# A transformer layer on eight cores: attention probabilities as matmul weights, padded bias rows, and the causal edge added by a matmul

### Which function is being tuned?

```python
xn = layernorm(x)                                   # x: (8, 2048, 2048)
# attention: E=2048, H=16 heads, KVH=4, D=128, HG=12 heads with a bias, R=32, SYM=4
q = rope(rms_norm((xn @ Wq.T) by head, q_norm_w))   # k the same, 4 key heads
v = (xn @ Wv.T) by head
Rq, Rk = (xn @ Wrq.T), (xn @ Wrk.T)                 # 12 heads x 32
bias = einsum('bhsr,bhtr->bhst', Rq, Rk)
sym = bias[:, :SYM]
bias[:, :SYM] = (sym + sym.transpose(0, 1, 3, 2)) * 0.5
bias = bias * graph_scale[None, :, None, None]      # heads 12 to 15: none
scores = where(causal, q @ k.T / sqrt(128) + bias, min)
attn = softmax(scores)
x = x + (attn @ v) @ Wo.T + (gelu(xn @ W0.T + bias0) @ W1.T + bias1)   # 8192 hidden
```

### What was edited?

Five parts. (1) The probabilities of a unit become the stationary operand (the weights), 128 queries at a time, and the values with a column of ones are the moving one (129 columns), so output and denominator come from the same matmul, with the queries on the partitions. VectorE divides, TensorE transposes the result back in a score slot, VectorE copies it out; the logarithm and exponential of the denominators on ScalarE are gone. (2) The factors of the bias go through DRAM into blocks of 128 rows, in which rows of other heads are zero, so that the bias is one matmul of 128 rows for all of heads 0 to 11; heads 0 to 3 have both of their products in it. (3) The causal edge is a matmul of the identity with a triangle of -30000, on top of the scores, in place of GpSimd's multiplication. (4) The prologue stages through six blocks, and its transposes, keys and values have another order and other banks. (5) The weighting of a unit comes three units after its scores (two before), and the next head's query matmuls are spread with a period of ten units (nine before), the sums of squares two units behind the squares (one before).

```diff
-LAG = 2
+LAG = 3
-        FILLER[9 * _c + 1 + _i] = [(_c, _ec + _k) for _k in range(_n)]
+        FILLER[10 * _c + _i] = [(_c, _ec + _k) for _k in range(_n)]
-SQUARE_AT = {9 * c + 7: c for c in range(4)}
-SUMSQ_AT = {9 * c + 8: c for c in range(4)}
+SQUARE_AT = {10 * c + 6: c for c in range(4)}
+SUMSQ_AT = {10 * c + 8: c for c in range(4)}
+TURN_AT = [l + LAG + 3 for l in LAST]
...
+    place = [n % 6 if n < NP1 else n % 3 for n in range(len(fills))]
+    def acc(i, j):
+        return bank(ACC[i % 2], j * 129, 129) if j < 3 else bank(ACC3, 0, 129)
...
+    def wait_slot(e, x):
+        n = slot_no[x]
+        if n >= 3:
+            kind, i = slot_order[n - 3]
+            if kind == "u":
+                e.wait_ge(s_exp, i + 1)
+            else:
+                e.wait_ge(s_aT, i + 1)
...
         def score(h, ui):
             mm = e.matmul(out, col(KT + g * S + tt * 128, 128),
-                          col(QT + (h % 2) * S + q0, 512 - off), start=True, stop=(h >= HG))
+                          col(QT + (h % 2) * S + q0, 512 - off), start=True,
+                          stop=(h >= HG and tt < 4 * sc))
             if h < HG:
-                rk, rq = RSK + g * S, RSQ + g * S
-                mm = e.matmul(out, ar[jo:jo + 32, rk + tt * 128:rk + tt * 128 + 128],
-                              ar[jo:jo + 32, rq + q0:rq + q0 + 512 - off],
-                              start=False, stop=(h >= SYM), tile_position=(jo, 0))
-                if h < SYM:
-                    mm = e.matmul(out, ar[jo:jo + 32, rq + tt * 128:rq + tt * 128 + 128],
-                                  ar[jo:jo + 32, rk + q0:rk + q0 + 512 - off],
-                                  start=False, stop=True, tile_position=(jo, 0))
+                m = j // 2 if g == 0 else (g + 1) % 2
+                mm = e.matmul(out, col(PAD + j * S + tt * 128, 128),
+                              col(MOV + m * S + q0, 512 - off), start=False, stop=(tt < 4 * sc))
+            if tt >= 4 * sc:
+                mm = e.matmul(bank(SB[slot_no[("u", u)] % 3], off, 128), identS[:, :], triS[:, :],
+                              start=False, stop=True)
             mm.then_inc(s_qk, 1)
...
         def weighted(u):
-            p = col(PB + (u % 8) * 512 + off, 512 - off)
-            e.matmul(bank(AVB[i % 2], off, 512 - off), col(VO + tt * 512 + g * 128, 128), p,
-                     start=(tt == 0), stop=last)
-            e.matmul(bank(DENB, off, 512 - off), onesS[:, :], p, start=(tt == 0),
-                     stop=last).then_inc(s_den, 1)
+            v = VO + tt * VT + g * 130
+            for j in range(shift(sc, tt) // 128, 4):
+                p = PB + (u % 8) * 512 + j * 128
+                mm = e.matmul(acc(i, j), col(p, 128), col(v, 129), start=(tt == 0 and j in (0, 3)),
+                              stop=(j >= 2 and tt == 4 * sc + j))
+            mm.then_inc(s_av, 1)
+
+        def turned(i):
+            wait_slot(e, ("t", i))
+            e.wait_ge(s_on, i + 1)
+            b = SB[slot_no[("t", i)] % 3]
+            for j in range(4):
+                mm = e.matmul(bank(b, j * 128, 128), tmpb((i % 2) * 256 + j * 64, 128), identS[:, :],
+                              start=True, stop=True)
+            mm.then_inc(s_tn, 1)
...
+        def outputs(i):
+            e.wait_ge(s_av, h * NU + LAST[sc] + 1)
+            k = (i % 2) * 4
+            a3 = bank(ACC[i % 2], 0, 387).rearrange("p (j d) -> p j d", d=129)
+            e.reciprocal(rcS[:, k + 3:k + 4], acc(i, 3)[:, 128:129]).then_inc(s_rc, 1)
+            e.reciprocal(rcS[:, k:k + 3], a3[:, :, 128:129].rearrange("p j d -> p (j d)")
+                         ).then_inc(s_rc, 1)
+            for j in (3, 0, 1, 2):
+                ts = e.tensor_scalar(tmpb((i % 2) * 256 + j * 64, 128), acc(i, j)[:, 0:128],
+                                     rcS[:, k + j:k + j + 1], None, ALU.mult)
+            ts.then_inc(s_on, 1)
         def attended(i):
-            e.tensor_tensor(dst, bank(AVB[i % 2]), tmp[:, 512 + (i % 2) * 512:1024 + (i % 2) * 512],
-                            ALU.mult).then_inc(s_aT, 1)
+            e.tensor_copy(dst, bank(SB[slot_no[("t", i)] % 3])).then_inc(s_aT, 1)
...
     def prog_gpsimd(e):
-                    e.tensor_tensor(p, p, triS[:, :], ALU.mult).then_inc(s_msk, 1)
...
-    base["tri"] = np.triu(np.ones((128, 128), f32)).astype(BFD)
+    base["tri"] = (np.tril(np.ones((128, 128), f32), -1) * f32(-30000.0)).astype(BFD)
```

More of the change, by code:

```diff
@@ L34, with score_slots @@
     for _i, _n in enumerate((3, 3, 3, 3, 2, 2)):
-        FILLER[9 * _c + 1 + _i] = [(_c, _ec + _k) for _k in range(_n)]
+        FILLER[10 * _c + _i] = [(_c, _ec + _k) for _k in range(_n)]
         _ec += _n
-SQUARE_AT = {9 * c + 7: c for c in range(4)}
-SUMSQ_AT = {9 * c + 8: c for c in range(4)}
-RMSLN_AT = {9 * c + 8: c for c in range(4)}
-RMSEXP_AT = {9 * c + 9: c for c in range(4)}
-PACED = False
+SQUARE_AT = {10 * c + 6: c for c in range(4)}
+SUMSQ_AT = {10 * c + 8: c for c in range(4)}
+RMS_AT = {10 * c + 9: c for c in range(4)}
+TURN_AT = [l + LAG + 3 for l in LAST]
 def shift(sc, tt):
     return max(0, 128 * (tt - 4 * sc))
+def score_slots():
+    order = []
+    for step in range(H * NU + LAG + 4):
+        if step < H * NU:
+            order.append(("u", step))
+        for h in range(H):
+            for sc in range(4):
+                if h * NU + TURN_AT[sc] == step:
+                    order.append(("t", h * 4 + sc))
+    return order, {x: n for n, x in enumerate(order)}
 def build():
@@ L137, in build @@
     s_gs = sem("s_gs")
-    s_fill = [sem("s_fill%d" % i) for i in range(3)]
+    s_fill = [sem("s_fill%d" % i) for i in range(6)]
     s_cons = sem("s_cons")
@@ L168, in build @@
     s_exp = sem("s_exp")
[L169 to L172, removed]
+    s_av = sem("s_av")
+    s_rc = sem("s_rc")
+    s_bf = sem("s_bf")
+    s_on = sem("s_on")
+    s_tn = sem("s_tn")
+    s_rsp = [sem("s_rsp0"), sem("s_rsp1")]
+    s_pz = sem("s_pz")
+    s_ones = sem("s_ones")
+    s_pad = [sem("s_pad%d" % i) for i in range(4)]
+    s_mov = [sem("s_mov0"), sem("s_mov1")]
     s_aT = sem("s_aT")
@@ L199, in build, with stage @@
     fill_no = {f: n for n, f in enumerate(fills)}
+    place = [n % 6 if n < NP1 else n % 3 for n in range(len(fills))]
+    turn = [place[:n].count(place[n]) for n in range(len(fills))]
+    before = [max([m for m in range(n) if place[m] == place[n]], default=None)
+              for n in range(len(fills))]
+    def stage(n):
+        p = place[n]
+        return stg[:, p * 2048:(p + 1) * 2048] if p < 3 else colf(PAD + (p - 3) * 4096, 2048)
     ring = [f for f in fills if f[0] in ("rq", "rk", "wq", "wo", "w0", "w1")]
@@ L239, in fill @@
             n = fill_no[f]
-            if n >= 3:
-                e.wait_ge(s_cons, n - 2)
+            if before[n] is not None:
+                e.wait_ge(s_cons, before[n] + 1)
             src = {"x": lambda: d_x[f[1] * 128:(f[1] + 1) * 128, :],
@@ L249, in fill @@
                    }[f[0]]()
-            o = (n % 3) * 2048
-            e.dma_start(stg[:, o:o + 2048], src).then_inc(s_fill[n % 3], 16)
+            e.dma_start(stage(n), src).then_inc(s_fill[place[n]], 16)
         nf = 0
@@ L261, in prog_sync @@
             e.dma_start(dst, src[:, :]).then_inc(s_const2, 16)
+        while fills[nf] != ("rk", 2):
+            fill(fills[nf])
+            nf += 1
+        e.wait_ge(s_rsp[0], 16 * 8)
+        e.wait_ge(s_pz, 1)
+        for j in range(4):
+            r = 64 * (j % 2)
+            for k, t in ((0, 3), (1, 0)):
+                e.dma_start(ar[r + 32 * k:r + 32 * k + 32, PAD + j * S:PAD + (j + 1) * S],
+                            d_r[t, 32 * j:32 * j + 32, :]).then_inc(s_pad[j], 16)
+        for j in range(4):
+            r, m = 64 * (j % 2), j // 2
+            for k, t in ((0, 0), (1, 3)):
+                e.dma_start(ar[r + 32 * k:r + 32 * k + 32, MOV + m * S:MOV + (m + 1) * S],
+                            d_r[t, 32 * j:32 * j + 32, :]).then_inc(s_mov[m], 16)
         while fills[nf] != ("wq", 3):
@@ L272, in prog_sync @@
             nf += 1
+            if 2 <= h <= 9:
+                j = (h - 2) % 4
+                if h <= 5:
+                    e.wait_ge(s_pz, h)
+                else:
+                    e.wait_ge(s_qk, (h - 1) * NU)
+                e.dma_start(ar[32 * j:32 * j + 32, PAD + j * S:PAD + (j + 1) * S],
+                            d_r[3 + (h + 2) // 4, 32 * j:32 * j + 32, :]).then_inc(s_pad[j], 16)
+            if h in (2, 4):
+                m = h // 2 - 1
+                e.wait_ge(s_qk, h * NU)
+                e.dma_start(col(MOV + m * S, S), d_r[m + 1, :, :]).then_inc(s_mov[m], 16)
             if h == 12:
@@ L334, in prog_tensor, with transposes @@
     def prog_tensor(e):
-        def transposes(i):
+        def transposes(i, g0, g1):
             wait_cast(e, ("x", i))
-            for g in range(4):
+            for g in range(g0, g1):
                 n = i * 4 + g
@@ L360, in key_sums, with first_values @@
```

(144 more changed lines are left out.)

297 lines of the change are left out of this document (122 added, 175 removed).

### Where does the old version spend its time?

One profiled execution on the slowest core, in us unless ns is written; L12 is line 12 of the kernel. 1 busy time (PEld: TensorE's weight loads), 2 busy tenths in 40 slices (PEclk: granted clock), 3 DMA queues, 4 the chain that ended last, 5 costly groups with the idle time before them and its releaser, 6 DMA issues.

```text
span 3303.6 us, 38838 instructions; the slowest of 8 cores (3243.7 to 3303.6 us)
## 1 busy us (share of the span) xinstructions
PE 3118.6 (94%) x14032; PEld 1318.0 (40%) x14032; DVE 773.9 (23%) x1007; ACT 822.6 (25%) x1390; POOL 126.7 (4%) x260
## 2 busy tenths in 40 slices
PE   4669899999999988989999999999999999999999
PEld 2334332233333333434444444444444444444444
DVE  4532321122222232222111112222221111122221
ACT  2331354456665675001111110000011111100000
POOL 0000010011111111000000000000000000000000
PEclk8789998799999999999999999999999999999999
DMA  6212200010100204776444446666644444466664
GB/s 216 104 52 77 93 22 20 20 36 23 34 23 21 85 1 142 216 190 225 152 152 151 152 153 233 191 191 191 191 172 153 153 153 153 150 190 190 191 191 133
DMA packets 94504, 428.40 MB, mean 130 GB/s; under 512 B 11632, under 2 KB 17776, under 8 KB 52080
## 3 DMA queue, kind: packets, MB, share of 16 engines
q1 hardware_dynamic: 75888, 392.35, 36.3%
q10 hardware_dynamic: 18432, 33.56, 2.7%
HBM read 381.83 MB, written 44.04 MB: 129 GB/s over the span
## 4 chain that ended last, share of the span: by engine, by line
PE 86%; DMA 5%; ACT 3%; issue 3%; DVE 2%; POOL 0%; ACTq 0%; DVEq 0%; SPq 0%; POOLq 0%
PE psum L566 27%; PE psum L546 27%; PE psum L422 8%; PE psum L464 4%; PE psum L492 4%; PE psum L494 3%; PE psum L460 3%; PE psum L406 3%; PE psum L529 2%; DMA zsp<-tmp 2%; PE psum L368 2%; PE psum L353 2%; DMA tmp<-xT 2%; ACT ar L652 1%; PE psum L468 1%
## 5 line engine op out<-in xcount | busy, mean ns | idle before, releaser
L566 PE MATMUL psum<-ar,wrg 128*128 128x512 bf16 x4096 | 884.4, 379 | 2.3 <-ACT ar L736 2.3
L546 PE MATMUL psum<-xnA,wrg 128*128 128x512 bf16 x4096 | 884.4, 379 | 0.0
L780 DVE CAST wrg<-stg 128x2048 bf16<-128x2048 f32 x294 | 361.2, 1229 | 1444.5 <-PE psum L546 723.9
L566 PEld LDWEIGHTS psum<-ar,wrg 128*128 128x128 bf16 x4096 | 400.6, 98 | 486.0 <-issue 3.2
L546 PEld LDWEIGHTS psum<-xnA,wrg 128*128 128x128 bf16 x4096 | 400.8, 98 | 483.3
L698 ACT ACTIVATE ar<-psum,cstS 128x512 bf16<-128x512 f32 (+3 forms) x640 | 396.7, 623 | 347.4 <-PE psum L464 166.8
L736 ACT ACTIVATE ar<-psum,b0S 128x512 bf16<-128x512 f32 x256 | 175.9, 687 | 1147.5 <-PE psum L546 1147.4
L492 PE MATMUL psum<-ar 128*128 128x512 bf16 (+3 forms) x640 | 232.6, 363 | 11.6 <-ACT tmp L681 5.9
L529 PE MATMUL psum<-ar,wrg 128*128 128x512 bf16 x1024 | 226.5, 383 | 13.9 <-DVE tmp L936 13.7
L460 PE MATMUL psum<-ar 128*128 128x512 bf16 (+3 forms) x640 | 231.9, 363 | 1.9 <-ACT ar L658 1.9
L494 PE MATMUL psum<-ar,onesS 128*128 128x512 bf16 (+3 forms) x640 | 232.2, 363 | 0.0
(11 more groups left out here) (63 smaller groups left out, 1227.8 us busy)
## 6 DMA issues: line engine op xcount, KB each, us to landing
stg<-w SPq DMA_DIRECT2D x256, 1024.0 KB, 6.1
stg<-x SPq DMA_DIRECT2D x16, 1024.0 KB, 6.3
stg<-wq SPq DMA_DIRECT2D x16, 1024.0 KB, 5.5
stg<-wo SPq DMA_DIRECT2D x16, 1024.0 KB, 9.8
tmp<-xT SPq DMA_DIRECT2D x64, 256.0 KB, 5.7
zsp<-tmp ACTq DMA_DIRECT2D x64, 256.0 KB, 6.3
tmp<-zsp SPq DMA_DIRECT2D x64, 256.0 KB, 8.4
outT<-tmp ACTq DMA_DIRECT2D x64, 256.0 KB, 8.9
```

The source lines that it names most:

```text
L546: mm = e.matmul(bank(n % 4), wrg[:, b:b + 128], xnA[:, ec * 1024 + c * 512:ec * 1024 + c * 512 + 512], start=(ec == 0), stop=(ec == NEC - 1))
L566: mm = e.matmul(bank(4 + i % 4), wrg[:, b:b + 128], col(j * 1024 + c * 512), start=(j == 0), stop=(j == 63))
L780: e.tensor_copy(dst, src(f)).then_inc(s_cons, 1)
```

### How fast was the old version?

| what | value |
|---|---|
| time of the profiled execution | 3305.15 us |
| span of its slowest core (core 7) | 3303.6 us |
| spans of the other cores | 3243.7 to 3297.1 us |
| busy PE, DVE, ACT, POOL | 3118.6, 773.9, 822.6, 126.7 us |
| attention (first score to last weighting), from the trace | about 377 to 1307 us |
| exponential of the scores, L698 | x640, 396.7 us, mean 623 ns |
| feed-forward matmul of 512 columns, L546 | x4096, 884.4 us busy, which is 0.216 us each; mean 379 ns |
| transposing matmul of 128 columns, L343 | x256, 28.0 us busy, mean 262 ns |
| other activations of 128x512 in attention (L652, L665, L681, L688) | mean 592 to 632 ns |

### What was predicted before the run?

The prediction took TensorE to set attention's end, ScalarE's exponentials close behind; 3305 - 200 (matmul work) - 40 (clock) - 35 (sums of squares) - 25 (prologue) + 75 (ScalarE, VectorE) = 3080, then 3070 us with the last two heads; range 2990 to 3160.

### Did it help?

Faster: a run takes 10.3% less time than it did.

The kernel after takes 0.897 of the time before (95% interval 0.882 to 0.912). The profiled execution took 2974.53 us against 3305.15, 331 us less; the prediction of 3070 us and its whole range, from 2990 us on, lie above that. The median of the four runs (3062.95 us) holds two runs in which one die ran at a lower clock, so the comparison uses the others, 2974.53 and 2976.38 us.

What follows compares the result with a forecast made beforehand.

Steps and rivals of the forecast that it cites:

- TensorE standing idle: Attention: 35 us of sums-of-squares waits gone, against 75 us charged anew for meeting ScalarE and VectorE; +40 us.
- the 10 us for the last two heads: Last two heads of attention, formerly bound by ScalarE, lose two activations a chunk: 3080 becomes 3070 us.
- what the 32-row matmul costs: Attention's bias matmul: entering and leaving 32 rows costs about 0.2 us for each of 480 units; padding saves 95 us.
- narrow matmuls pipeline: Attention's weighting: 2,176 matmuls of 129 columns at 56 ns, about 125 us in place of 232, 107 us less.
- The rival: Attention's weighting: each narrow matmul waits and drains, 262 ns, 570 us in all, kernel about 3500 us; slower given chance 0.02.
- 50 us given back to ScalarE: Attention: TensorE meets ScalarE where no query matmuls fill the gap, 4.6 us against some 2.8; 50 us added.
- VectorE's turn: Attention: reciprocals, scalings and copies stand between last weighting and transposes and hold a score slot; 20 to 30 us more.
- the sums of squares: Attention: their 43.8 us of waits for ScalarE mostly go when moved two units later; 35 us less.
- the prologue at 25 us: Before attention: six transfers in flight and a changed order give perhaps 25 us.
- the clock: Attention: 0.88 where 32-row matmuls were densest, near 1 with full rows; worth up to 50 us, 40 in the sum.
- the ScalarE theory: Attention, denominators once a chunk: exponentials stand right behind, so only 30 to 50 us less, about 3265 us, with new waits.

### Why the prediction had the direction and the large terms right, and the size wrong

**The main cause.** TensorE sets the end in attention. Most of the 331 us went there, 263 us, because it streams fewer columns, no longer switches between matmuls of 32 and 128 rows, and keeps its full clock; 62 us came before attention, in the prologue. The largest miss is a charge of 50 us for TensorE waiting on ScalarE's exponentials, of which 2.8 us came. The parts of attention, in us:

| part of attention | predicted | found | from |
|---|---|---|---|
| into and out of the 32-row matmul, 480 units | -95 | -90 | 0.10 us in and 0.10 us out, less where a wait followed and hid the second |
| second bias matmul of heads 0 to 3 | -29 | -29 | 69,632 columns at 2.4 GHz |
| weighting and denominators in one pass | -107 | -109 | 2,176 matmuls at 58 ns against 235 us |
| edge and transposing matmuls | +30 | +29 | 512 at about 56 ns |
| clock | -40 | -59 | 0.88, 0.91 and 0.97 in 238, 255 and 254 us before, 1.00 after |
| TensorE standing idle | +40 | -11 | 56 us before, 45 after, short pauses counted |
| matmuls that run to their end before a pause | 0 | +7 | 0.16 us each, 93 pauses before, 135 after |
| sum | -201 | -262 | measured -263 |

The clock line rests on these two stretches besides the first one with 0.88:

```profile
615.00:870.00 255.00, 243.75 (x968) 0.91 0.08 26
870.00:1124.00 254.00, 240.62 (x1008) 0.97 0.08 26
```

The lines are estimates, added up over all matmuls of the slowest core from the start of each to the start of the next; a 512-column matmul takes 0.216 us there at the full clock. The clock line is the share under 1.00 times the stretch; it is this large on the slowest cores alone: on the fastest core, with 0.97, 0.98 and 0.98 in the same stretches, it is 17 us. The +40 of the prediction are 35 us of waits gone and 75 us charged anew. Two runs bear the sum out. The kernel before with its bias over 128 rows lost 119.9 us of attention: 90 us of steps and 58 of clock, less 21 us by which its pauses grew and 7 of matmuls run to their end, make 120. With most denominator matmuls left out on top of that, 68 of 102 us came at once, and 24 of the rest stood in waits for the square and for GpSimd's mask: TensorE's columns are time there, but part of it is lost again to engines that it then meets.

The miss of 95 us in the whole is 47 us of waits for ScalarE that did not come, 37 us more from the prologue and 19 us more from the clock; the other differences, none above 11 us, nearly cancel. One of them is the 10 us for the last two heads, taken as bound by ScalarE: TensorE waited there for 13 of 76 us before and for 9 of 64 after.

**Right: what the 32-row matmul costs.** The prediction read it from three starts in the timeline, 0.31 and 0.32 us where the neighbours had 0.21. Putting those matmuls into the kernel after, with the same data and columns and a clock of 1.00, brought back the same two steps, 0.10 us each in units of every width. Attention grew by 78.6 us, 0.164 us a unit in place of 0.2, because the waits of TensorE fell by 11 us at the same time and fewer matmuls had to run to their end before a wait. The Trainium skill, in TensorEngine Tiling (Array Packing), section Tiling Modes, says that changing the tiling mode drains TensorE; the trace agrees so far as it shows a cost at each change, about 0.1 us each way.

**Right: narrow matmuls pipeline.** That 129 columns with fresh weights cost about 57 ns was taken from eight transposes, and it held for 2,176 of them: from start to start the median is 57 ns over attention, and they took about 126 us in all, where the prediction had 125. The rival, 262 ns each and 570 us, is excluded.

**Wrong: 50 us given back to ScalarE.** This was the step that failed. The prediction compared 4.6 us of ScalarE's work in four units without query matmuls with 2.8 us of TensorE's, and made a stall of most of the difference. TensorE waited 2.8 us in all for the exponentials. The explanation that first offered itself, that the third unit between scores and weighting absorbs the burst, is refuted: with two units attention took 645.0 us, not more. What is left is argued and not tested: a backlog of 1.8 us fits into the three score slots, and it is made good while the next sixteen query matmuls run, since over a head of 42 us ScalarE has only about 32 us of work (its activations in attention, 509 us, over 16 heads). The stall itself was measured as absent, also with two units of distance (1.2 us) and in the kernel before with its bias over 128 rows and most denominators left out (0.2 us). Summing an engine's work over a stretch says that it falls behind; it costs time only when the buffers run out.

**Right in size, on another path: VectorE's turn.** The prediction charged 20 to 30 us because the division of the outputs stands ahead of the transposes and holds a score slot. The transposes waited 0.1 us and the scores 1.4 us for a slot that VectorE held. What came instead is 19.1 us of waits of the next chunk's weighting (a chunk is 512 queries): one of the accumulator banks is shared by all chunks, and the first matmuls of a chunk have to wait until VectorE has scaled its old content out. The near agreement of the size is luck.

**Right in size, the reason open: the sums of squares.** The prediction took 35 us off for moving them two units behind the squares, and their waits fell by 27.5 us, from 43.8 to 16.3. That the distance alone did it is not shown: in the kernel before, one unit more took 41 us off this wait and put 35 us on others.

**Wrong: the prologue at 25 us.** It gave 61.6. Before, TensorE was idle for 109.7 of its 377 us, after for 70.5 of 315, and its granted clock rose from 0.89 to 0.95, while its busy time, for nearly the same number of matmuls (1236 and 1234), fell by 23 us. The waits before (total, times, longest):

```profile
PE psum L343 <- DVE wrg L776: 31.9, 6, 18.1
PE psum L353 <- DVE tmp L802: 24.8, 8, 3.5
PE psum L343 <- ACT ar L591: 24.0, 8, 9.5
PE psum L368 <- DVE ar L780: 8.4, 1, 8.4
```

and after:

```profile
PE psum L429 <- DVE wrg L877: 46.2, 13, 17.4
PE psum L520 <- DVE ar L981: 5.7, 2, 2.9
PE psum L439 <- ACT ar L695: 5.4, 2, 2.7
```

The keys' wait for the bank that VectorE still read (24.8 us) and the transposes' wait for ScalarE (24.0 us) are gone or down to a few us, in a kernel that has three banks for the keys in place of two and puts half a transposed block between keys and values; more is now waited for the normalized x. I had looked at the transfers, and a run with three staging blocks in the kernel after shows that they were the small part: the first score came 10.9 us later (1 to 11 us, core against core), and 51 us stayed. How these 51 us divide between order and banks was not tried.

**Undersized: the clock.** The prediction had the density of the 32-row matmuls as the cause. With them in the kernel after, it was 1.00. In the kernel before it came back to 1.00 with the bias over 128 rows, though TensorE's waits for the square were longer then (54.4 us), and to 0.98 and more with the 32-row matmuls kept and those waits moved to other places, though TensorE then waited about as long in all (some 55 us in place of 57). So neither the 32-row matmuls by themselves nor the waits by their length bring the clock down; the kernel before, which has both in its own order, lost about 59 us to it on its slowest core. What in that order does it is open.

**What mattered little.** GpSimd's mask in the kernel before held TensorE up for 5.0 us, about a third of what the 256 edge matmuls cost (14 us). But the faster TensorE got, the more it would have cost: 13.7 and 27.0 us in the two runs that sped it up. That GpSimd put back into the kernel after would cost more than 14 us was not tried.

### What carries over to other kernels?

Read the distance from start to start in the timeline, not the mean duration of a line: that gave 369 ns for the 32-row matmul and 363 for its neighbours, and hid a cost of 0.2 us a unit. In this kernel a 32-row matmul among 128-row ones saved nothing. Padding it with zero rows took room and a pass of the factors through DRAM in the prologue, whose price was not measured by itself; the prologue became shorter all the same. Before a charge is set for an engine that falls behind, compare the backlog with the buffers between the two, and for a stretch full of idle time read which of its waits are for banks and order, before the transfers. To test an engine's stall, count the waits for it in the trace of a variant, and do not go by the total alone: the kernel before without most denominators hit the time that the ScalarE theory asked for (3258 against about 3265 us), with none of its waits.

### What did the runs show of the hardware that was not expected?

- Leaving TensorE's work out lowered its clock: without most denominator matmuls and with the 32-row ones kept, the granted clock of the first stretch of attention fell from 0.88 to 0.73 on the slowest core, and of 102 us only 50 were won. On all eight cores the clock of that stretch was 0.73 to 0.83, where before it was 0.88 to 0.98. With 128 rows, the same cut left the clock at 0.99 or 1.00 in that stretch and won 68 us.
- The eight cores run the same program on other data, and yet the clock of the first stretch of attention was 0.88 on two cores, 0.91 on one and 0.96 to 0.98 on the other five before. Of the 60 us between the slowest and the fastest core, 33 lie in attention; the rest lies in the projection (18 us) and ahead of the first score (8 us). After, all cores have 0.994 or 0.995 over the span, and their spans differ by 9.1 us.
